# Last stage of a graph network kernel: first products from the ring of sums, weights loaded a stage ahead, nodes normalised and turned by groups, rows written by groups

### What does this kernel compute?

```python
def _L1_gnn_ref(h, src, dst, rel_type, norm, bases, w_comp):      # 3125 nodes, 50000 edges
    weight = jnp.einsum('rb,bio->rio', w_comp, bases)             # 32 relations, 8 bases of 256 x 256
    xw = jnp.einsum('ni,rio->nro', h, weight)
    msg = xw[src, rel_type] * norm
    return jax.nn.relu(jax.ops.segment_sum(msg, dst, num_segments=h.shape[0]))

def _L1_ffn_ref(x, Wr, br, W1, b1, W2, b2, gamma, beta):          # x: 1 x 3125 x 256
    routing_weights = jax.nn.softmax(jnp.mean(x, axis=1) @ Wr + br, axis=-1)
    ...                                                           # scaled by capacity, softmax again
    top_w, top_i = jax.lax.top_k(rw_tok, 2)                       # the same 2 experts for every node
    h = jax.nn.gelu(jnp.einsum('nd,edf->enf', xf, W1) + b1[:, None, :], approximate=False)
    y = jnp.einsum('enf,efd->end', h, W2) + b2[:, None, :]
    ...                                                           # weighted sum of the two experts
    return _layer_norm(out + x, gamma, beta)

x = x + _L1_gnn_ref(_layernorm(x), src, dst, edge_type_32, edge_weight1, L1_gnn_bases, L1_gnn_w_comp)
x = x + _L1_ffn_ref(_layernorm(x)[None], ...)[0]
```

### What was edited?

The ring of window sums, the bases, the router's weights and the last layer's scale and shift get buffers that live through both stages (class Third). The loads of the weights are issued at the start of sum_relations. The last flush after the loop is gone: the last four tiles (21 to 24) are multiplied first, straight out of the ring, and 21 tiles instead of 25 are read back. Tiles are taken in five groups (21 to 24, 0 to 5, 6 to 11, 12 to 17, 18 to 20). VectorE normalises a group when its last tile is measured, and TensorE turns that group's tiles between the products of the next group, the last group's after all products; the sums over nodes are made by group. The freed ring holds the hidden rows and the second expert weights. At the end, the rows are finished in three groups: tiles 0 to 14 behind unit 6, tiles 15 to 19 behind unit 8, tiles 20 to 24 behind unit 9; the roots for them are taken on ScalarE behind the Gelus of units 7, 9 and 9. The pieces in which SyncE writes the output are unchanged.

```diff
-        kept = whole.enter_context(ExitStack())
-        coefs = kept.enter_context(nc.sbuf_tensor("slot_coefs", [P, KT, BASES], F32))
+        coefs = sb("slot_coefs", [P, KT, BASES])
...
-        sum_relations(nc, common, iota, esrc, fine, coefs, xn_dram, z_dram)
-        kept.close()
-        third_update(nc, common, a, X, iota, ident, ones, z_dram, out)
+        third = Third(lambda name, shape: whole.enter_context(nc.sbuf_tensor(name, shape, F32)), whole.enter_context(nc.semaphore("w_in6")))
+        sum_relations(nc, common, a, iota, esrc, fine, coefs, third, xn_dram, z_dram)
+        third_update(nc, common, a, X, iota, ident, ones, third, z_dram, out)
...
+class Third:
+
+
+    def __init__(self, sb, w_in):
+        self.z, self.bases = sb("window_sums", [P, DC * BASES, ZT * WT, WIN]), sb("bases", [P, BASES, DC, D])
+        self.wr, self.br = sb("wr", [P, DC, E8]), sb("br", [P, E8])
+        self.gam, self.bet = sb("gam", [P, D]), sb("bet", [P, D])
+        self.w_in = w_in
+
+
+def sum_relations(nc, common, a, iota, esrc, fine, coefs, third, table, z_dram):
...
-        z = sb("window_sums", [P, K, ZT * WT, WIN])
+        z = third.z
...
+            sp.dma_start(third.bases[:, :, :, :], a["L1_gnn_bases"].rearrange("b (c p) d -> p b c d", p=P)).then_inc(third.w_in, 16)
+            sp.dma_start(third.wr[:, :, :], a["L1_ffn_Wr"].rearrange("(c p) e -> p c e", p=P)).then_inc(third.w_in, 16)
+            sp.dma_start(third.br[:, :], a["L1_ffn_br"].partition_broadcast(P)).then_inc(third.w_in, 16)
+            sp.dma_start(third.gam[:, :], a["L1_ffn_gamma"].partition_broadcast(P)).then_inc(third.w_in, 16)
+            sp.dma_start(third.bet[:, :], a["L1_ffn_beta"].partition_broadcast(P)).then_inc(third.w_in, 16)
...
-            sp.dma_start(z_dram[NT], z[:, :, (NT - 1) % ZT * WT:((NT - 1) % ZT + 1) * WT, :].rearrange("p k w n -> p k (w n)")
-                         ).then_inc(flushed[0], 16)
-            sp.wait_ge(flushed[0], 16 * (STEPS // 2 + 1) + 1)
+            sp.wait_ge(flushed[0], 16 * (STEPS // 2) + 1)
             sp.wait_ge(flushed[1], 16 * (STEPS // 2) + 1)
...
+        bases, held, wr, br, gam, bet = third.bases, third.z, third.wr, third.br, third.gam, third.bet
         AHEAD_Z = 4
+        GROUPS_Z = [range(NT - ZT, NT), range(0, 6), range(6, 12), range(12, 18), range(18, NT - ZT)]
+        ORDER = [t for group in GROUPS_Z for t in group]
+        FROM = [sum(len(group) for group in GROUPS_Z[:g]) for g in range(len(GROUPS_Z) + 1)]
         z = [sb(f"z{k}", [P, DC * BASES, P]) for k in range(AHEAD_Z)]
...
+        free = held[:, :, :, :].rearrange("p k w n -> p (k w n)")
+        hid = [free[:, k * FC * 2 * HALF:(k + 1) * FC * 2 * HALF].rearrange("p (f n) -> p f n", f=FC) for k in range(2)]
+        free = free[:, 2 * FC * 2 * HALF:]
+        W2 = [free[:, k * FC * D:(k + 1) * FC * D].rearrange("p (f d) -> p f d", f=FC) for k in range(K2)]
...
+        U = CHUNKS * K2
+        WRITTEN = [(slice(0, 3 * CT), U - 5, U - 4, U - 3), (slice(3 * CT, 4 * CT), U - 3, U - 2, U - 1), (slice(4 * CT, NT), U - 1, U - 1, U - 1)]
...
-            sp.dma_start(bases[:, :, :, :], a["L1_gnn_bases"].rearrange("b (c p) d -> p b c d", p=P)).then_inc(w_in, 16)
-            sp.dma_start(wr[:, :, :], a["L1_ffn_Wr"].rearrange("(c p) e -> p c e", p=P)).then_inc(w_in, 16)
-            sp.dma_start(br[:, :], a["L1_ffn_br"].partition_broadcast(P)).then_inc(w_in, 16)
-            sp.dma_start(gam[:, :], a["L1_ffn_gamma"].partition_broadcast(P)).then_inc(w_in, 16)
-            sp.dma_start(bet[:, :], a["L1_ffn_beta"].partition_broadcast(P)).then_inc(w_in, 16)
-            for t in range(NT):
-                if t >= AHEAD_Z:
-                    sp.wait_ge(z_ready, t - AHEAD_Z + 1)
-                sp.dma_start(z[t % AHEAD_Z][:, :, :], z_dram[t + 1]).then_inc(z_in[t % AHEAD_Z], 16)
+            for n in range(NT - ZT):
+                if n >= AHEAD_Z:
+                    sp.wait_ge(z_ready, ZT + n - AHEAD_Z + 1)
+                sp.dma_start(z[n % AHEAD_Z][:, :, :], z_dram[n + 1]).then_inc(z_in[n % AHEAD_Z], 16)
...
-            act.wait_ge(var_ready, 13)
-            nc.scalar.activation(root[:, :], var[:, :], ACT.Sqrt).then_inc(std_ready, 1)
-            copy_transposed(nc.scalar, XNT, xnt_ps, psum_free, xnt_ready)
+            for g, group in enumerate(GROUPS_Z):
+                o = slice(group[0], group[-1] + 1)
+                act.wait_ge(var_ready, 13 + g)
+                nc.scalar.activation(root[:, o], var[:, o], ACT.Sqrt).then_inc(std_ready, 1)
+                for n, t in enumerate(group, FROM[g]):
+                    act.wait_ge(xn_turned, n + 1)
+                    nc.scalar.activation(XNT[:, :, t * P:(t + 1) * P], xnt_ps[:, n % 2, 0:D].rearrange("p (c n) -> p c n", c=DC),
+                                         ACT.Copy).then_inc(xn_copied, 1)
...
-            act.wait_ge(var_ready, 14)
-            nc.scalar.activation(root[:, :], var[:, :], ACT.Sqrt).then_inc(std_ready, 1)
+                for g, (_, _, _, gelus) in enumerate(WRITTEN):
+                    if gelus == unit:
+                        act.wait_ge(var_ready, 18 + g)
+                        nc.scalar.activation(root[:, WRITTEN[g][0]], var[:, WRITTEN[g][0]], ACT.Sqrt).then_inc(std_ready, 1)
...
+            def turn(n):
+                pe.wait_ge(xn_ready, n + 1)
+                if n >= 2:
+                    pe.wait_ge(xn_copied, n - 1)
+                for c in range(DC):
+                    mm = nc.tensor.transpose(xnt_ps[:, n % 2, c * P:(c + 1) * P], XN[:, ORDER[n], c * P:(c + 1) * P], ident[:, :])
+                mm.then_inc(xn_turned, 1)
+
+            for g, group in enumerate(GROUPS_Z):
+                for m, t in enumerate(group, FROM[g]):
+                    if m >= ZT:
+                        pe.wait_ge(z_in[t % AHEAD_Z], 16 * (t // AHEAD_Z + 1))
+                    if m >= 2:
+                        pe.wait_ge(z_added, m - 1)
+                    for n, (c, b) in enumerate((c, b) for c in range(DC) for b in range(BASES)):
+                        k = c * BASES + b
+                        of = z[t % AHEAD_Z][:, k, :] if m >= ZT else held[:, k, t % ZT * WT:(t % ZT + 1) * WT, :].rearrange("p w n -> p (w n)")
+                        mm = nc.tensor.matmul(z_ps[:, m % 2, 0:D], of, bases[:, b, c, :],
+                                              start=(n == 0), stop=(n == DC * BASES - 1))
+                    mm.then_inc(z_ready, 1)
+                    if g and m > FROM[g]:
+                        for n in range(FROM[g - 1], FROM[g]):
+                            if n - FROM[g - 1] == m - FROM[g] - 1 or (m == FROM[g + 1] - 1 and n - FROM[g - 1] > m - FROM[g] - 1):
+                                turn(n)
+            for n in range(FROM[-2], FROM[-1]):
+                turn(n)
...
-            normalise(dve, link, X, XN, stats, aggr, var[:, :], root[:, :], tmp[:, :], var_ready, std_ready, 13, xn_ready, measured=True)
-
-
-            dve.wait_ge(psum_free, GROUPS)
-            link(V.tensor_reduce(parts[:, :, :], XNT[:, :, 0:N].rearrange("p c (t n) -> p c t n", t=NT), AX.X, ALU.add))
...
+            def finish(g, n):
+
+                o = slice(GROUPS_Z[g][0], GROUPS_Z[g][-1] + 1)
+                link(V.tensor_copy(var[:, o], aggr[:, o, 1]))
+                inverse_root(dve, link, var[:, o], root[:, o], tmp[:, o], var_ready, std_ready, n)
+                for t in GROUPS_Z[g]:
+                    V.tensor_scalar(XN[:, t, :], X[:, t, :], aggr[:, t, 0:1], root[:, t:t + 1],
+                                    ALU.subtract, ALU.mult).then_inc(xn_ready, 1)
+
+            def node_sums(g):
+                lo, hi = GROUPS_Z[g][0] * P, min((GROUPS_Z[g][-1] + 1) * P, N)
+                dve.wait_ge(xn_copied, FROM[g + 1])
+                link.note(V.tensor_reduce(parts[:, :, g], XNT[:, :, lo:hi], AX.X, ALU.add))
+
+            for g, group in enumerate(GROUPS_Z):
+                for m, t in enumerate(group, FROM[g]):
+                    dve.wait_ge(z_ready, m + 1)
+                    V.scalar_tensor_tensor(X[:, t, :], z_ps[:, m % 2, 0:D], 0.0, X[:, t, :], ALU.max, ALU.add).then_inc(z_added, 1)
+                    dve.wait_ge(z_added, m + 1)
+                    measure(dve, link, X, stats, aggr, t)
+                link.wait()
+                finish(g, 13 + g)
+                if g:
+                    node_sums(g - 1)
+            node_sums(len(GROUPS_Z) - 1)
+            link.wait()
...
+            def spread_of(g):
+                link.wait()
+                o = WRITTEN[g][0]
+                link(V.tensor_copy(var[:, o], aggr[:, o, 1]))
+                link(V.tensor_scalar(var[:, o], var[:, o], EPS, None, ALU.add))
+                dve.sem_inc(var_ready, 1)
+
+            def rows_out(g):
+                o = WRITTEN[g][0]
+                dve.wait_ge(std_ready, 18 + g)
+                link(V.reciprocal(root[:, o], root[:, o]))
+                link(V.tensor_tensor(tmp[:, o], root[:, o], root[:, o], ALU.mult))
```

(78 more changed lines are left out.)

### What does the profiler show before the change?

How to read it: one execution, slowest core, us unless ns; L and a number is a source line. 1 busy time by engine, 2 the same in 40 slices (tenths; PEclk the granted TensorE clock), 3 DMA queues, 4 the chain that set the end, 5 groups by cost and what they waited for, 6 DMA issues and landing times. The chain is left out here.

```text
span 2207.9 us, 37391 instructions
## 1 busy us (share of the span) xinstructions
PE 1690.9 (77%) x9026; PEld 1362.8 (62%) x9027; DVE 1306.3 (59%) x3751; ACT 679.7 (31%) x1522; POOL 1069.2 (48%) x1102
## 2 busy tenths in 40 slices
PE   0666668888885799999985556677766759996996
PEld 0344446666663677777764456676766658874775
DVE  5488877777777621131357778888888821126325
ACT  1011136655661232222325533334433300002221
POOL 0627777666630257777743177777777700000000
PEclk9977678877887679999997878888888879997998
DMA  3313334444422032233333545554555554411001
GB/s 126 117 47 93 103 111 120 116 114 116 117 60 76 1 53 73 73 96 83 101 114 80 174 116 162 160 160 141 162 161 149 152 199 153 152 59 43 1 1 58
DMA packets 166967, 231.39 MB, mean 105 GB/s; under 512 B 35716, under 2 KB 125478, under 8 KB 163558
## 3 DMA queue, kind: packets, MB, share of 16 engines
q0 software_dynamic: 47392, 105.58, 17.5%
q1 hardware_dynamic: 116176, 121.33, 17.4%
q10 hardware_dynamic: 3318, 3.50, 0.5%
HBM read 176.67 MB, written 106.07 MB: 128 GB/s over the span
## 5 line engine op out<-in xcount | busy, mean ns | idle before, releaser
L451 POOL DMA_INDIRECT shared_space<-xn_table,edge_source x391 | 385.1, 985 | 245.0 <-issue 99.4
L1947 PE MATMUL part<-coef,held 128*128 128x128 f32 x2368 | 352.9, 315 | 178.6 <-ACT held L1937 110.2
L451 POOL DMA_INDIRECT edge_rows<-xn_table,edge_source x391 | 383.9, 982 | 199.9 <-issue 111.9
L1947 PEld LDWEIGHTS part<-coef,held 128*128 128x128 f32 x2368 | 333.1, 226 | 198.6 <-DVE coef L1957 154.8
L718 PE MATMUL part<-shared_space,hot 128*128 x832 | 311.5, 514 | 84.1 <-DVE shared_space L1043 44.1
L1969 DVE SCALAR_TENSOR_TENSOR window_sums<-window_sums,fine_keep,part 128x256 f32 x592 | 284.2, 480 | 78.4 <-PE part L1947 65.5
L1937 ACT ACTIVATE held<-edge_rows 128x256 f32 x592 | 197.3, 404 | 318.9 <-POOLq L448 169.8
L1362 POOL DMA_INDIRECT gall<-attention_table,attention_source x256 | 245.6, 960 | 78.1 <-issue 78.1
L718 PEld LDWEIGHTS part<-shared_space,hot 128*128 128x128 f32 x832 | 190.2, 252 | 136.9 <-issue 111.2
L1043 DVE TENSOR_TENSOR shared_space<-shared_space,part 128x257 f32 x416 | 175.0, 421 | 119.3 <-PE part L718 79.1
L1957 DVE SCALAR_TENSOR_TENSOR coef<-iota,fine_target,slot_coefs 128x128 f32<-128x128 f32 x592 | 204.6, 347 | 0.0
(11 more groups left out here) (442 smaller groups left out, 2067.9 us busy)
## 6 DMA issues: line engine op xcount, KB each, us to landing
basis_sums<-window_sums SPq DMA_DIRECT2D x75, 1024.0 KB
z<-basis_sums SPq DMA_DIRECT2D x25, 1024.0 KB, 4.8
expert_rows<-ys SPq DMA_DIRECT2D x20, 640.0 KB, 3.6
shared_space<-expert_rows SPq DMA_DIRECT2D x25, 512.0 KB, 5.0
W<-in_L_ffn_W SPq DMA_DIRECT2D x20, 512.0 KB, 5.2
low_rows<-attention_digits SPq DMA_DIRECT2D x32, 256.0 KB, 3.4
xn_table<-shared_space SPq DMA_DIRECT2D x10, 640.0 KB, 3.6
shared_space<-xn_table,edge_source POOLq DMA_INDIRECT x391
```

The source lines that it names most:

```text
L451: pool.indirect_dma_start(rows[:, b % ring, 0:D], None, table, bass.IndirectOffsetOnAxis(ap=esrc[:, b:b + 1].bitcast(U32), axis=0)).then_i ...
L1947: mm = nc.tensor.matmul(part[:, n, c * P:(c + 1) * P], held[n][:, c * P:(c + 1) * P], coef[n][:, :, :].rearrange("p b w -> p (b w)"), star ...
```

### How long did it take before?

| what | value |
|---|---|
| time, median of 3 runs | 2209.23 us (2208.93 to 2210.61) |
| profiled execution, its own time | 2209.66 us |
| profiled execution, span | 2207.9 us |
| TensorE busy over the span | 1690.9 us (77%) |
| VectorE busy over the span | 1306.3 us (59%) |
| granted TensorE clock, 1790 to 1800 us | 0.50 |
| granted TensorE clock, 1800 to 1810 us | 0.68 |
| granted TensorE clock, 1810 to 1820 us | 1.00 |
| TensorE busy, 1990 to 2000 us and 2000 to 2010 us | 1.02 us and 0.00 us |

### What did the forecast say?

The prediction took the time as TensorE's chain with three standstills: hand-over, mean and end rows. Savings of 17.5 + 1 + 5 + 6 = 29.5 us gave 2180 us; it predicted 2179.5 us, range 2168 to 2189.

### Faster or slower?

The kernel now needs 1.6% less time.

The changed kernel takes 2173.57 us (median of 4 runs, 2171.20 to 2176.09) against 2209.53 us for the kernel before (median of 4, 2208.93 to 2210.61): 36.0 us less, a ratio of 0.9841 with a 95% interval of 0.9829 to 0.9853. The profiled execution took 2171.20 us, the lowest of the four, with a span of 2169.4 us, 38.5 us under that of before.

A forecast was written before the change was run, and what follows sets the result against it.

The forecast's parts named there:

- The hand-over, 17.5 us and 1 us of clock: Between the stages: first product no longer waits for flush, bases and sums read back, 17.5 us less; shorter idle keeps 1 us.
- The mean behind the last product, 13.7 us less: Last product to node sum's end, ahead of the router: only the last three tiles left, 7 us instead of 20.7.
- The turns between the products, 8.6 us given back: The other 22 tiles turned on TensorE's path between products: 44 transposes at 0.195 us, 8.6 us back, net 5 less.
- The end, 6 us less: Rows after the last root: five take 2.0 us instead of 25 in 9.98; VectorE's last unit starts some 2 later.
- The router's chain stays: Behind the mean: the router's chain was said to stay, with no gain counted.
- The way to a slower kernel, a stall of 1.6 us at every turn: Between products: each of 22 turns stops the stream some 1.6 us more, 35 us back, 2215 us; slower had chance 0.02.

### Why was the prediction right, and where a size was off?

The main cause of the gain is the hand-over between the stages: the first product no longer waits for a flush, a load of weights and a read of sums in a row on one queue of transfers, and starts 1.75 us behind the last window sum instead of 20.05. With the loads put back and the sums sent through memory the wait was 20.11 us again, and the kernel took 2190.86 us instead of 2173.57.

- **The hand-over, 17.5 us and 1 us of clock.** Right: the first product starts 18.3 us sooner, and the first tile took 8.87 us to its add instead of 10.08, 1.2 us less, with some 2.4 us less of it at a granted clock of 0.50. Moving only the weights, or only taking the sums from the ring, would have brought less than half: with the weights loaded late the time from the last window sum to the first add grew by 12.8 us, with the sums through memory by 11.0, with both by 19.5 (these are variants of the changed kernel, each with that part undone).
- **The mean behind the last product, 13.7 us less.** The prediction kept 7 us, for the last group's three tiles. Right: 7.47 us are left of 20.68, 13.2 less.
- **The turns between the products, 8.6 us given back.** This is the step that was off, in size: "44 transposes at 9.75 / 50 = 0.195 us are 8.6 us given back". Between the first and the last add 3.75 us came back. The 9.75 us of before were the pace of a round of turning and copying, with two buffers and one copy of 0.60 us for every four transposes; it was no price of TensorE. Between products a transpose costs it 0.11 us, as doing 17 turns twice showed (3.71 us for 34 transposes). And only 17 of the 22 turns stand ahead of the last add; the other five run behind the last product. They are not free either: ScalarE copies their tiles before it takes the last group's root, which starts some 0.8 us later for it, within the 7.47 us. So the net gain at the mean was 9.5 us, not 5.
- **The end, 6 us less.** Right, a little small: from the last add of unit 8 to the span's end 28.7 us became 21.3, 7.4 less. The prediction had 8 us off the rows and 2 us back. The delay of the last unit by the five rows ahead of it was put at 2 us and is 1.6. With all rows put back to the end the kernel took 2180.20 us, 6.6 more by the medians and 8.3 more by that stretch.
- **The router's chain stays.** Right: from the node sum to the first up product 15.1 us before and 15.3 after.
- **The way to a slower kernel, a stall of 1.6 us at every turn.** It did not happen: up to the last product the chain of waits goes from products to 0.22 us of transposes and back, with no wait between them. A copy takes 0.38 us, 6.91 us of products stand between one turn and the next, and where two turns stand together (0.44 us) each has a buffer of its own.

The transposes' duration is 273 ns in the trace of the changed kernel (median of 50), and a price of 0.273 us would have made 9.3 us of the 34 that were done a second time, which took 3.71 us. The Trainium skill, page TensorE: Matmul & The Clock Gate, Part 4 (PE-mode transpose), gives about 275 ns for one in a kernel, next to a figure for bf16, where these are f32. The trace agrees with that as a duration; what it takes from the stream of products is 0.11 us.

What stays open: the medians differ by 36.0 us where the stretches give 36.8, which is within the scatter of the stages ahead. The units became 0.6 us shorter, also with all rows put back to the end (167.1 before, 166.4 then), and the cause of that was not sought. What held the lower clock level in one tail and not in the other (last section) was not tried.

### What carries over to other kernels?

At a boundary between stages, follow the first product back through every transfer that it waits for: here flush, weights and read stood on one queue, and mending only the weights, or only the way of the sums (flush and read), would have left over half of the wait. Price an instruction that is moved into another stream by what it costs there, not by its pace where it waited in rounds with a copy. A pass over all tiles behind a stage (normalise, turn, write) is worth splitting by groups when the engines that it needs have time left during the stage: here 13.2 us behind the last product went for 3.75 us between the products. Then only the last group's share stays on the path, with what the group before it has left over: here five copies stood ahead of the last group's root.

### What did the runs show that was not expected?

- With tiles 0 to 20 in one large group, the 21 turns behind the last product ran at a granted clock of 0.50 throughout (1960 to 1974 us), at 0.62 us a turn with its copy, although TensorE came from 1.00 in the products and had stood idle for 3.57 us; in the kernel before, with the copies two tiles at a time and an idle time of 3.62 us ahead, the clock rose to 1.00 within the turns, and TensorE was busy for 4.00 of the 4 us from 1980 to 1984, where the one group had 3.31 of 4. The kernel with the large group took 12.8 us more than the one with five groups, where 9 to 10 were expected. The clock is not all of it: it also copied one tile at a time, and by the pace of both kinds of copy at either level of the clock (with one tile a copy 0.62 us a turn at 0.50 and 0.49 at 1.00, with two about 0.46 and 0.36) some 2.8 us go with the clock and 2.0 with the copies, as an estimate.
- Roots between the Gelus cost ScalarE two loads of its table at 1.28 us each, behind the Gelus of unit 7 and ahead of those of unit 8, and nothing of it reached the units' time (166.5 us with, 166.4 without).
